# Macaron block on eight cores: 160 instead of 256 queries per batch, maxima of four heads at a time, score banks of three key tiles

**Trace summary.** One profiled execution on the slowest core, in us unless ns is written; L12 is line 12 of the kernel. 1 busy time (PEld: TensorE's weight loads), 2 busy tenths in 40 slices (PEclk: granted clock), 3 DMA queues, 4 the chain that ended last, 5 costly groups with the idle time before them and its releaser, 6 DMA issues.

```text
span 427.6 us, 7096 instructions; the slowest of 8 cores (422.2 to 427.6 us)
## 1 busy us (share of the span) xinstructions
PE 397.9 (93%) x2538; PEld 306.0 (72%) x2538; DVE 310.2 (73%) x649; ACT 205.3 (48%) x423; POOL 108.7 (25%) x136
## 2 busy tenths in 40 slices
PE   5895999999999999999999886999999999999796
PEld 5884887888888778888888763666666555556696
DVE  3599778868597967979646587577677877744675
ACT  1572444432243233442335443477777888853332
POOL 0664351041002133030100041021314476321120
PEclk9796999999999999999999999699999999999999
DMA  6931124001000100001323098520660321000000
GB/s 163 310 94 29 46 75 171 2 0 51 0 1 2 49 2 25 1 2 49 149 82 116 5 239 228 193 75 3 224 199 3 79 72 51 1 2 2 0 2 25
DMA packets 17458, 30.14 MB, mean 70 GB/s; under 512 B 1872, under 2 KB 9360, under 8 KB 17424
## 3 DMA queue, kind: packets, MB, share of 16 engines
q1 hardware_dynamic: 14560, 20.79, 15.5%
q10 hardware_dynamic: 2672, 8.39, 6.3%
q0 software_dynamic: 192, 0.52, 0.4%
HBM read 18.91 MB, written 10.75 MB: 69 GB/s over the span
## 4 chain that ended last, share of the span: by engine, by line
PE 82%; DVE 8%; DMA 3%; issue 3%; ACT 2%; SPq 1%; POOL 0%; DVEq 0%; ACTq 0%
PE front_ps L1659 8%; PE front_ps L1644 7%; PE ffn_gate_ps L48 6%; PE ffn_gate_ps L49 5%; PE ffn_gate_ps L50 5%; PE ffn_out_ps L703 5%; PE ffn_out_ps L704 5%; PE ffn_out_ps L705 5%; PE max_ps L1621 4%; PE ffn_up_ps L50 4%; PE ffn_up_ps L48 4%; PE ffn_up_ps L49 4%; PE front_ps L1574 2%; PE front_ps L48 2%; PE ffn_mix_ps L687 2%
## 5 line engine op out<-in xcount | busy, mean ns | idle before, releaser
L1792 DVE TENSOR_REDUCE maxima<-max_ps 128x2 f32<-128x1024 f32 x64 | 77.5, 1221 | 17.5 <-PE max_ps L1621 17.3
L810 ACT ACTIVATE ffn_tanh<-ffn_gate_ps 128x512 f32<-128x512 f32 x48 | 28.8, 600 | 107.9 <-PE ffn_gate_ps L50 107.9
L1722 ACT ACTIVATE probs<-front_ps 128x512 f32<-128x512 f32 x128 | 69.1, 595 | 11.6 <-PE front_ps L1644 11.1
L1045 DVE SCALAR_TENSOR_TENSOR ffn_gated<-ffn_tanh,ffn_gate_ps 128x512 f32<-128x512 f32 x48 | 32.9, 685 | 38.2 <-ACT ffn_tanh L810 38.2
L1659 PE MATMUL front_ps<-probs,values 128*32 128x256 f32 x512 | 41.8, 399 | 0.7 <-ACT probs L1722 0.4
L703 PE MATMUL ffn_out_ps<-ffn_hidden_hi,block 128*128 128x512 f32 x96 | 40.6, 423 | 0.0
L704 PE MATMUL ffn_out_ps<-ffn_hidden_hi,block 128*128 128x512 f32 x96 | 38.4, 400 | 0.0
L705 PE MATMUL ffn_out_ps<-ffn_hidden_lo,block 128*128 128x512 f32 x96 | 38.3, 399 | 0.0
L888 POOL TENSOR_TENSOR ffn_mix<-ffn_row_exp,ffn_expo 128x512 f32<-128x512 f32 x16 | 16.4, 1045 | 80.7 <-DVE ffn_row_exp L1012 80.7
L1036 DVE TENSOR_TENSOR ffn_hidden_lo<-ffn_hidden,ffn_hidden_hi 128x512 fp32r<-128x512 f32 x48 | 36.3, 756 | 0.1
L1527 POOL TENSOR_TENSOR inverse_sum<-turned,minus_one 128x4 f32<-128x4 f32 x15 | 15.3, 1017 | 74.2 <-ACT turned L1583 74.2
(11 more groups left out here) (301 smaller groups left out, 989.0 us busy)
## 6 DMA issues: line engine op xcount, KB each, us to landing
k_stack<-x_sb SPq DMA_DIRECT2D x12, 256.0 KB, 2.4
k_stack<-wide_blocks SPq DMA_DIRECT2D x12, 256.0 KB, 5.7
x_sb<-in_x SPq DMA_DIRECT2D x4, 512.0 KB, 8.6
k_stack<-v_rows SPq DMA_DIRECT2D x4, 512.0 KB, 5.6
x<-x_sb SPq DMA_DIRECT2D x4, 512.0 KB, 3.2
wide_blocks<-k_stack SPq DMA_DIRECT2D x1, 2048.0 KB, 10.6
k_pack<-k_stack ACTq DMA_DIRECT2D x1, 2048.0 KB, 12.0
ffn_xhi<-k_stack ACTq DMA_DIRECT2D x1, 2048.0 KB, 7.9
```

Source lines behind the costliest of these rows:

```text
L1045: v.scalar_tensor_tensor(out=gated[:, :], in0=tanh[:, u % 2, :], scalar=1.0, in1=gate_ps[:, u % 2, :], op0=ALU.add, op1=ALU.mult).then_inc ...
L1722: act.activation(probs[:, pair % PROBS, j, :], score_ps[:, n % RING, :], ACT.Exp, scale=SCORE_SCALE).then_inc(ring_out, 1)
L1792: v.reduce_max(maxima[:, g % 2, m // 2, m % 2, :], max_ps[:, m % 2, :, :], axis=AXIS_X).then_inc(pair_max, 1)
```

**Timings so far.**

- time, median of 3 runs: 432.42 us (429.0 to 434.12)
- the profiled execution's own time: 429.46 us
- span of the profiled core (slowest of 8): 427.6 us
- spans of the 8 cores: 422.2 to 427.6 us
- mean granted TensorE clock of the cores: 0.976 to 0.988
- busy in the span: TensorE, VectorE, ScalarE, GpSimd: 93%, 73%, 48%, 25%
- the chain that ended last, by engine: TensorE 82%, VectorE 8%, DMA 3%, issue 3%, ScalarE 2%
- first and last score product with keys in partitions (start): 267.4 and 385.6 us

**Reference program.**

```python
x = x + 0.5 * ffn(layernorm(x), ...)
x = x + attn(layernorm(x), ...)
x = x + 0.5 * ffn(layernorm(x), ...)

def attn(x, ...):                  # lora_linear(x) = x @ W.T + b + 0.5 * (x @ B.T) @ A.T
    q, k, v = (split(lora_linear(x, W, b, B, A)) for each)
    scores = einsum('bhqd,bhkd->bhqk', q, k) * 16 ** -0.5
    out = einsum('bhqk,bhkd->bhqd', softmax(scores), v)
    return lora_linear(out, Wo, bo, Bo, Ao)

def ffn(h, ...):                   # n = all tokens
    queries = (h @ W_q).reshape(2, n, 64)      # pairs of tokens choose the experts of a token
    ...                                        # product-key top-8 of 512 experts
    mlp = silu(x @ gate_w) * (x @ up_w) @ down_w
    return mlp + experts
```

**Patch.** Each core takes 160 queries per batch: 128 own rows and 32 more. A fixed table, CORE_OF_PAIR, assigns each of the 1024 token pairs to a core so that the routing rows of a core's own tokens lie among its own rows and at most 32 others of each batch. At the second feed-forward block the routing rows are picked by products with 0/1 matrices (chosen) instead of transposes of tiles of their own. The rows are gathered in two tiles per batch that overlap by 96 rows.

The maxima are made for two groups, four heads, at a time (a double): four units as before with the 128 own queries, and a fifth in which the 32 extra queries of all four heads fill the 128 columns of one stationary operand (extra, built by GpSimd, zero outside each head's rows). The shift row moves from the last to the first copy, so that it lies in partitions 0 and 64; small products put the maxima there, and ScalarE and VectorE write the negated row straight into the query stacks in place of the DMA. The fourth copy of the widened query weights is a blank that GpSimd writes. Scores are taken in steps of 3, 3 and 2 key tiles of 160 queries, so three steps make a group. The projections and maxima are placed anew beside the steps, the second batch's key packs are loaded a group earlier, and the weights of the second feed-forward block are fetched again from group 11 on instead of 8.

```diff
-MINE = 2 * OWN
-MINE_TILES = MINE // P
-MINE_PER_BATCH = MINE // BATCH
-OWN_TILES, ROUTER_TILES = (0, 2), (1, 3)
+EXTRA = 32
+QUERIES = OWN // BATCH + EXTRA
+TILE_AT = (0, EXTRA)
+MINE_TILES = 2 * BATCH
+OWN_TILES = (0, 2)
...
-    def turn(self, pe, run, tiles, bank, ident):
+    def turn_batch(self, pe, b, bank, ident):
         for k in range(KT):
-            for i, t in enumerate(tiles):
-                at = (k * len(tiles) + i) * P
-                turned = pe.transpose(bank[:, at:at + P], self.xn(run, t)[:, k * P:(k + 1) * P], ident)
+            for i, at in enumerate(TILE_AT):
+                turned = pe.transpose(bank[:, k * QUERIES + at:k * QUERIES + at + P],
+                                      self.xn(b, b * QT + i)[:, k * P:(k + 1) * P], ident)
         turned.then_inc(self.turned, 1)
+    def turn_own(self, pe, run, b, bank, ident):
+        for k in range(KT):
+            turned = pe.transpose(bank[:, k * P:(k + 1) * P], self.xn(run, b * QT)[:, k * P:(k + 1) * P], ident)
+        turned.then_inc(self.turned, 1)
+    def choose_routers(self, pe, run, b, bank, chosen):
+        for k in range(KT):
+            for i in range(QT):
+                picked = pe.matmul(bank[:, k * P:(k + 1) * P], self.xn(run, b * QT + i)[:, k * P:(k + 1) * P],
+                                   chosen[:, b * QT + i, :], start=(i == 0), stop=(i == QT - 1))
+        picked.then_inc(self.turned, 1)
...
+            if u == BLANK_AT:
+                pool.wait_ge(up_ready, CHUNKS * FT)
+                proj.blank_on_gpsimd(pool, keep["first_wide"])
...
-KEY_PAIRS = KEY_TILES // 2
-QT = MINE_PER_BATCH // P
+STEPS = ((0, 1, 2), (3, 4, 5), (6, 7))
+QT = len(TILE_AT)
 HALF = SEQ // 2
-MAX_PAIRS = 2 * QT
+DOUBLES = GROUPS // 2
+MAX_UNITS = 5
...
-        act.activation(wide[:, i, k, :].rearrange("p (h r i) -> p h r i", r=HD, i=COPIES),
-                       heads.unsqueeze(3).broadcast_to([P, P // HD, HD, COPIES]).bitcast(F32), ACT.Copy
+        act.activation(wide[:, i, k, :].rearrange("p (h r i) -> p h r i", r=HD, i=COPIES)[:, :, :, 1:],
+                       heads.unsqueeze(3).broadcast_to([P, P // HD, HD, COPIES - 1]).bitcast(F32), ACT.Copy
...
 MAXIMA_BEHIND = {("query", 1): ((0, 0),), ("rows", 4): ((0, 1),), ("query", 2): ((0, 2),), ("query", 3): ((0, 3),),
-                 ("turn", 1): ((1, 0),), ("key", 5): ((1, 1),), ("max", 0): ((1, 2),), ("rows", 5): ((1, 3),)}
+                 ("turn", 1): ((0, 4),), ("key", 5): ((1, 0),), ("max", 0): ((1, 1),), ("rows", 5): ((1, 2),)}
 WIDEN_BEHIND = {("query", 3): ((1, 0),), ("turn", 1): ((1, 1),), ("max", 0): ((1, 2),), ("rows", 5): ((1, 3),)}
-BESIDE = {(0, 0): (("key", 6),), (0, 3): (("query", 4),), (1, 0): (("key", 7),), (1, 3): (("query", 5),),
-          (2, 0): (("rows", 6),), (2, 3): (("query", 6),), (3, 0): (("rows", 7),), (3, 2): (("mine_turn", 1),),
-          (3, 3): (("query", 7),), (4, 0): (("query", 8),), (4, 3): (("query", 9),), (5, 0): (("query", 10),),
-          (5, 3): (("query", 11),), (6, 0): (("query", 12),), (6, 3): (("query", 13),), (7, 0): (("query", 14),),
-          (7, 3): (("query", 15),)}
-MINE_STATS_GROUP, MINE_XN_GROUP = 0, 2
-OUT_TURN_AT, MAX_TURN_AT = 2, 1
+BESIDE = {(0, 0): (("key", 6),), (0, 1): (("query", 4),), (0, 2): (("key", 7),), (0, 3): (("query", 5),),
+          (0, 5): (("rows", 6),), (1, 0): (("query", 6),), (1, 1): (("rows", 7),), (1, 2): (("query", 7),),
+          (1, 5): (("mine_turn", 1),), (2, 1): (("query", 8),), (2, 3): (("query", 9),), (3, 1): (("query", 10),),
+          (3, 3): (("query", 11),), (4, 1): (("query", 12),), (4, 3): (("query", 13),), (4, 5): (("query", 14),),
+          (5, 1): (("query", 15),)}
+MAXIMA_BESIDE = {0: (1, 3), 1: (1, 4), 2: (2, 0), 3: (2, 1), 4: (2, 2)}
+MINE_STATS_AT, MINE_XN_AT = (0, 5), (1, 3)
+OUT_TURN_AT, MAX_TURN_AT = 2, 3
...
+def maxima_beside(g, st):
+    d, t = double_step(g, st)
+    ahead, u = MAXIMA_BESIDE.get(t, (DOUBLES, 0))
+    return ((d + ahead, u),) if d + ahead < DOUBLES else ()
...
+FIRST_BANK = (2 - len(ELEMENTS)) % 3
+PLACE = {e: n + FIRST_BANK for n, e in enumerate(ELEMENTS)}
...
-RING, PROBS = 3, 3
+RING, PROBS, GAP = 3, 3, 424
...
-    AGAIN_FROM = 8
+        return slice(q * QUERIES, (q + 1) * QUERIES)
+    AGAIN_FROM, SECOND_PACKS_FROM = 11, 3
...
-        def load_maxima(g):
-            if g == 0:
-                sp.wait_ge(first_max_out, 1)
-            else:
-                sp.wait_ge(ring_out, UP_TO["max", g])
-            for j in range(GROUP_HEADS):
-                row = j * TILE_ROWS + SHIFT_ROW
-                sp.dma_start(q_at(g)[row:row + 1, :].rearrange("o (t q) -> o t q", q=P).bitcast(F32),
-                             max_rows[j * QT:(j + 1) * QT, g % 2, :].bitcast(F32)).then_inc(max_in[g % 2], 16)
         sp.dma_start(bias_v[:, :], dram["bv"].partition_broadcast(P)).then_inc(bias_in, 16)
         sp.dma_start(bias_o[:, :], dram["bo"].partition_broadcast(P)).then_inc(bias_in, 16)
-        proj.store_key(sp, dram, 4)
-        load_maxima(0)
-        proj.store_key(sp, dram, 5)
-        load_maxima(1)
-        proj.store_key(sp, dram, 6)
-        load_maxima(2)
-        proj.store_key(sp, dram, 7)
-        for g in range(3, GROUPS):
-            load_maxima(g)
-            if g == 4:
-                sp.wait_ge(norm.turned, JT + 2 * CHUNKS)
-                project.load(sp, dram)
+        sp.dma_start(places[:, :], dram["places"]).then_inc(places_in, 16)
+        sp.dma_start(pair_numbers[:, :], dram["pair_numbers"].partition_broadcast(P)).then_inc(places_in, 16)
+        for m in range(PROJECTED, KEY_PRODUCTS):
+            proj.store_key(sp, dram, m)
+        sp.wait_ge(norm.turned, JT + 2 * CHUNKS)
+        project.load(sp, dram)
...
+        def place_extra(n):
+            d, i = divmod(n, 2)
+            pool.wait_ge(proj.q_lo_done, n + 1)
+            if d >= 2:
+                pool.wait_ge(pair_max, (d - 1) * MAX_UNITS)
+            pool.tensor_tensor(
+                extra[:, d % 2, i, i * 2 * STRIP:(i + 1) * 2 * STRIP].rearrange("p (j q) -> p j q", j=GROUP_HEADS),
+                q_at(n)[:, P:QUERIES].bitcast(F32).unsqueeze(1).broadcast_to([P, GROUP_HEADS, EXTRA]),
+                head_rows[:, :].unsqueeze(2).broadcast_to([P, GROUP_HEADS, EXTRA]), ALU.mult).then_inc(extra_set, 1)
...
+            if g % 2 == 0 and g + 4 < GROUPS:
+                for n in (g + 4, g + 5):
+                    place_extra(n)
...
-        def max_pair(g, m):
-            if m == 0:
-                pe.wait_ge(proj.q_lo_done, g + 1)
-            if m == 0 and g % SLOTS == 0:
-                pe.wait_ge(proj.k_in[pack_of(g)], 16)
-            if g * MAX_PAIRS + m >= 2:
-                pe.wait_ge(pair_max, g * MAX_PAIRS + m - 1)
-            qt, half = divmod(m, 2)
-            for j in (1, 0):
-                rows = slice(j * TILE_ROWS, j * TILE_ROWS + STACK_ROWS)
-                mm = pe.matmul(max_ps[:, m % 2, j, :], q_at(g)[rows, qt * P:(qt + 1) * P],
-                               k_packs[pack_of(g)][rows, g % SLOTS, half * HALF:(half + 1) * HALF],
-                               start=True, stop=True)
-            mm.then_inc(pair_scored, 1)
+        def rows_of_head(j):
+            return slice(j * TILE_ROWS, (j + 1) * TILE_ROWS)
+        def unit_free(d, u):
+            if u % 2 == 0:
+                pe.wait_ge(proj.q_lo_done, 2 * d + min(u // 2, 1) + 1)
+            if u == 0 and 2 * d % SLOTS == 0:
+                pe.wait_ge(proj.k_in[pack_of(2 * d)], 16)
+            n = d * MAX_UNITS + u
+            if n >= 2:
+                pe.wait_ge(pair_max, n - 1)
+        def own_maxima(d, u, j):
+            g, half = 2 * d + u // 2, u % 2
+            return pe.matmul(max_ps[:, (d * MAX_UNITS + u) % 2, j, :], q_at(g)[rows_of_head(j), 0:P],
+                             k_packs[pack_of(g)][rows_of_head(j), g % SLOTS, half * HALF:(half + 1) * HALF],
+                             start=True, stop=True)
+        def extra_maxima(d, u):
+            pe.wait_ge(extra_set, 2 * (d + 1))
+            for half in range(2):
+                for i in range(2):
+                    g = 2 * d + i
+                    mm = pe.matmul(max_ps[:, (d * MAX_UNITS + u) % 2, half, :], extra[:, d % 2, i, :],
+                                   k_packs[pack_of(g)][:, g % SLOTS, half * HALF:(half + 1) * HALF],
+                                   start=(i == 0), stop=(i == 1))
+            return mm
+        def max_unit(d, u):
+            unit_free(d, u)
+            if u == MAX_UNITS - 1:
+                extra_maxima(d, u).then_inc(pair_scored, 1)
+            else:
+                own_maxima(d, u, 1)
+                own_maxima(d, u, 0).then_inc(pair_scored, 1)
         def ring_free(n):
             ring_slot_free(pe, n)
             return score_ps[:, n % RING, :]
-        def turn_group_max(g):
-            out = ring_free(PLACE["max", g]) if g else front_free("max", 0)
-            pe.wait_ge(group_max, g + 1)
```

(198 more changed lines are left out.)

265 lines of the change are left out of this document (139 added, 126 removed).

**Forecast.** TensorE bounds attention: 1.2 us saved in each of 16 groups, 19 us, plus 3 us from query projections and a 2.7 us wait, less about 3 us of costs, make 22 us. Predicted 410 us, range 400 to 421.

**Outcome.** The edit saved 1.3% of the run time.

| | before | after |
|---|---|---|
| time, median | 431.55 us | 425.53 us (4 runs, 425.03 to 426.1) |
| ratio to before | | 0.9872, 95% interval 0.9843 to 0.9901 |
| span of the profiled core | 427.6 us | 423.6 us |
| mean granted clock of the cores | 0.976 to 0.988 | 0.959 to 0.976 |
| scores with keys in partitions, first to last start | 267.4 to 385.6 us | 266.4 to 381.4 us |

The kernel became 1.3% faster, where 410 us, 5% faster, was predicted. By the ratio that is 5.5 us (the two medians differ by 6.0). Some executions of a kernel run one die at a lower granted clock and some per cent longer; they count in the medians and ranges, and the ratios leave them out.

What follows compares the result with a forecast made beforehand.

Steps and rivals of the forecast that it cites:

- TensorE to set the pace of attention: Attention, 267 to 386 us: TensorE sets the pace; a group falls from 6.2 to about 5.0 us, 19 us in 16 groups.
- The value products: TensorE in each attention group: value products estimated at 1.7 us for 2.3.
- scores and maxima at 1.9 us a group: TensorE in each attention group: 16 score products stream 160 columns for 256, maxima units fall; 1.9 us for 2.7.
- two and half of the fifth: Maxima on TensorE, per group: four units fall to two and half of the fifth, within the 1.9 us for 2.7.
- narrower projections: Query projections on TensorE, 0.9 us each before: narrower ones give 3 us.
- late packs, extra stacks and the tail: Costs against the gain, about 3 us: second key pack wanted two groups earlier, GpSimd's extra stacks, 0/1 picks lengthening the tail.
- The wait of 2.7 us for the maxima's DMA: Ahead of the first scores: this wait of 2.7 us goes.
- The second key pack is wanted two groups earlier: Pack of the second key features, wanted two groups earlier: one of the costs of together about 3 us.
- The tail from the last scores to the end: End of the kernel: picks by 0/1 matrices lengthen it, one of the costs of together about 3 us.
- The strongest way to the other side: Attention steps: round trip holds them, three cost what four did; packs, stacks, tail add 8 us: 440 us; slower, chance 0.03.

**Why the prediction was wrong.**

The direction was right and the size was not: 22 us were forecast, 5.5 measured.

**What was right.** The prediction took TensorE to set the pace of attention, and it did: VectorE's reductions fell by 29 us and the exponentials by 23 us of busy time, and the time fell by 5.5. The value products (float32, 32 stationary columns) do follow their moved columns, 0.57 us for four of 256 columns and 0.41 us for four of 160; they fell from 2.28 to 1.75 us a group, forecast 2.3 to 1.7. That is 8.5 us of TensorE's work in 16 groups, and the real source of the gain: with scores, exponentials and value products cut to 160 columns in the old kernel and nothing else changed, it became 8.3 us faster.

**The step that failed: scores and maxima at 1.9 us a group.** The prediction let the score products stream 160 columns for 256, let the maxima fall from four units a group to "two and half of the fifth", and so took scores and maxima from 2.7 to 1.9 us a group, 13 us in all. They stayed at 2.7: the six steps of two groups (a double), without their value products, took 0.76, 2.11, 0.65, 0.76, 0.76 and 0.39 us, 5.4 us together. The main cause is the fifth unit, which costs TensorE six times what one of the others does; the lesser one is that narrower score products hardly get shorter.

**Main cause: the fifth unit is not a unit like the others for TensorE.** For VectorE it is one reduction of 1.22 us like any other. On TensorE a unit for one group is two products of 512 columns, each in one row half of the array (64 of its 128 rows), and they run beside the scores. What it adds is seen from steps without a unit, taken where TensorE meets no wait inside them. In the kernel before, two key tiles took 0.43 us up to the value products (376.70 to 377.13), and 0.67 with a unit:

```profile
376.70 0.51 PE L1644 MATMUL front_ps<-q_packs,ffn_xlo 64*128 64x256 f32 x4
377.13 0.64 PE L1659 MATMUL front_ps<-probs,values 128*32 128x256 f32 x8
```

In the kernel after, three key tiles took 0.50 us (364.00 to 364.50), and 0.76 with a unit; two took 0.39, and 0.65 with one:

```profile
364.00 0.57 PE L1740 MATMUL front_ps<-q_packs,ffn_xlo 64*128 64x160 f32 x6
364.50 0.48 PE L1773 MATMUL front_ps<-probs,values 128*32 128x160 f32 x8
```

So a unit of one group adds 0.24 to 0.26 us. The fifth, for the extra queries of four heads, is four products of 512 columns that take all 128 rows, and its step took 2.11 us for 0.50: 1.61 us more. Of these, 1.13 us are its own products, which run beside nothing, and 0.48 us come from the scores of the two heads, which otherwise run beside each other and now stand before and behind it. Per group the maxima went up, from 0.96 us (four units) to 1.33 (two units and half a fifth); at the price of the others, two and a half units would be 0.65. The difference is 0.68 us a group, 11 of the 13 us, an estimate from these step lengths. With the four products of each fifth unit issued twice (0.94 us more each time), groups 4 to 11, which hold four such units, took 3.7 us more, the whole of it, and the kernel 4.0 us more, of 7.5 in eight doubles. No run leaves the fifth unit out, so its whole price in the kernel's time stays an estimate.

**The lesser cause: narrower score products.** Per group the scores went from 1.72 to 1.39 us (four steps of 0.43; two of 0.50 and one of 0.39), and fewer steps are part of that. Behind each other in one row half, score products in rounded float32 are held by loading their 128 stationary columns, not by the columns they move. With 96 instead of 160 columns moved they still started 0.11 us apart and the kernel took 424.7 us, 0.2 us from the 425.5 it took with 160. With 64 instead of 128 columns held, and all 160 moved, they started 0.075 us apart and the kernel took 420.8 us: the load's floor was worth 4.0 us there, and not 13. With scores, exponentials and value products cut to 160 columns in the old kernel, scores and maxima of a step still took 0.65 us for 0.67. The Trainium skill, in "TensorE: Matmul & The Clock Gate", section "LDWEIGHTS (loading the stationary operand)", gives a load as its number of columns divided by 1.2, in ns; by it 128 columns make 107 ns, an estimate. The traces agree, with starts 0.11 to 0.12 us apart below. The query projections show it most plainly. In the kernel before, with 256 columns moved (TensorE's timeline, start first):

```profile
316.50 0.28 PE L49 MATMUL front_ps<-mine_xhi,wide_blocks 128*128 128x256 f32 x1
316.62 0.28 PE L50 MATMUL front_ps<-mine_xlo,wide_blocks 128*128 128x256 f32 x1
316.73 0.28 PE L48 MATMUL front_ps<-mine_xhi,wide_blocks 128*128 128x256 f32 x1
```

and in the kernel after, with 160:

```profile
334.93 0.28 PE L50 MATMUL front_ps<-mine_xhi,q_wide 128*128 128x160 f32 x1
335.04 0.28 PE L51 MATMUL front_ps<-mine_xlo,q_wide 128*128 128x160 f32 x1
335.16 0.27 PE L49 MATMUL front_ps<-mine_xhi,q_wide 128*128 128x160 f32 x1
```

The starts are 0.12 us apart with 256 columns and 0.11 us with 160. A whole query projection took 0.84 us for 0.90, so of the 3 us that narrower projections were to give about 1 us was there.

**What the prediction did not price: the later re-fetch.** It listed late packs, extra stacks and the tail as the costs, and not that the second feed-forward block's weights are now fetched again from group 11 instead of 8. The projection of the first batch shares its place with two of these pieces and waited for all four. On the slowest core TensorE stood still for 3.7 us ahead of the last group and then ran at a clock of 0.50 (1.2 GHz), with 3.78 us for products that took 1.99 us at full clock. With a wait for three pieces, all that the shared place needs, the kernel took 421.2 us, ratio 0.9789 for 0.9872: 3.6 us back.

**And the clock.** Before, every core was at full clock from 350 to 386 us. After, four cores fell below 0.80 already from 362 to 368 us, ahead of the stall. What TensorE did there: groups 12 to 15 have no maxima beside their steps, where before only groups 14 and 15 had none. Four small products of 16 rows and four transposes stand there too, but they stood in the kernel before as well, at full clock. With the wait for three pieces, five of eight cores still fell, from 360.5 to 363.7 us on, and their spans were 414.9 to 419.4 us against 412.5 to 413.0 for the three at full clock. With ten spare products of 512 columns in the five steps from group 12, step 2, to group 14, step 0, seven of eight stayed at full clock in that stretch. The Trainium skill, in "TensorE: Matmul & The Clock Gate", section "What's actually happening", says that the throttled state is the default and that activity releases it. The run with the spare products agrees, with seven cores of eight at 1.00 for three. That the thin last groups bring the clock down rests on one profiled execution with the spare products and one without; which of the cores fall differs, and why is open. What it costs in the kernel's time (419.6 us with the spare products, 421.2 without) is within the intervals and stays an estimate of 2 to 5 us.

**Smaller terms.** The wait of 2.7 us for the maxima's DMA ahead of the first scores did go, as forecast, but the scores began only 1.0 us earlier on the profiled cores, and 0.2 us in the median of the eight. The front now holds a fifth unit and a wait of 0.6 us for VectorE ahead of the turned maxima; that these took the gain was not tested. The second key pack is wanted two groups earlier: TensorE stood still for 1.39 us before its first use on the profiled core, for 0.96 us on one other and for 0.3 us or not at all on six, as forecast in kind; that this wait is the pack's was read from its place and not tested. The tail from the last scores to the end, which the prediction let grow, did not change: 42.0 and 42.2 us.

The strongest way to the other side was that steps are held by the round trip of bank, exponential and value product, not by columns, and that the kernel ends at 440 us. That was not what happened: narrowing alone gave 8.3 us in the old kernel, through 0.16 us less of value products in each step.

The sum, as the runs leave it: of the 22 us forecast 16.5 are missing. The 13 us for scores and maxima did not come, nor did 2 of the 3 us for projections, and 3.6 us were given back at the late pieces. That makes 18.6, 2 us more than are missing; of the 3 us that the prediction set against the gain, only the 1.4 us at the second key pack are seen.

**What to carry to other kernels.**

Before a product is made narrower, look at the spacing of its starts at two widths in the same trace: here rounded float32 products with 128 stationary columns came every 0.11 to 0.12 us at 256 and at 160 moved columns, so narrowing pays only in products that are above that. Price a packed unit on each engine by itself: the fifth unit was one reduction like the others on VectorE, and six times a unit on TensorE (1.61 us for 0.26), because it takes all rows, runs beside nothing and parts what ran beside each other. When a fetch is moved later, follow who shares its place, and wait for the pieces that the place needs, not for all.

**What was not expected of the hardware.**

The clock can fall where TensorE hardly stops: with the wait for three pieces, five of eight cores went to 0.50 between 360 and 374 us, with TensorE counted as busy for 11.3 to 11.6 us of the 12 us up to 362 us, as on the three that stayed at 1.00 (11.3). In the run with two spare products a step, one of eight went to 0.50 there. Half the stationary columns took 0.12 us off three products that move the same 160 columns.
